# Gated cross-attention and LoRA block: one more tile of quantised rows transposed by the DMA, four more constant products, new engine orders

## The edit

Tile 3's quantised rows are transposed by a DMA issued from SyncE's list (`transpose_rows(3)`, behind W piece 3) in place of `transpose_xq(3)` on TensorE and `transposed_xq(3)` on VectorE. `warm_up(12)` becomes `warm_up(16)`, and the later warm-up calls of 4 and 2 stand elsewhere. The lists of all five engines are in a new order, throughout; the amount of other work stays. The two router loads move from ahead of `load_ctx(7)` to behind W piece 11. An unused function goes. Shown are the first part and the DMA list; what is left out is order alone, of calls that both kernels make.

```diff
--- before.py
+++ after.py
@@ -229,7 +229,7 @@
 
         XD = 2
 
-        XQ_BY_DMA = (4, 5, 6, 7)
+        XQ_BY_DMA = (3, 4, 5, 6, 7)
 
         CORR_FIRST = (3, 4, 5, 6, 7)
 
@@ -320,12 +320,9 @@
                 sp.dma_start(x_sb[:, t % XS, :], x[t // TB, (t % TB) * P:(t % TB + 1) * P, :]).then_inc(x_in[t], 16)
 
             def transpose_rows(t):
-                if t == TB:
-                    for i in XQ_BY_DMA:
-                        if i < TB:
-                            sp.wait_ge(xq_t_in[i], 16)
                 sp.wait_ge(xq_rows_ready, 2 * (t + 1))
-                sp.wait_ge(att_done[t - TB], NH)
+                if t >= TB:
+                    sp.wait_ge(att_done[t - TB], NH)
                 sp.dma_start_transpose(xq_t[:, t % TB, :, :], xq_rows(t)).then_inc(xq_t_in[t], 16)
 
             def transpose_high(t):
@@ -385,66 +382,67 @@
             load_x_half(0)
             load_x_half(1)
             load_ctx(0)
+            load_x(1)
             load_ctx(1)
-            load_x(1)
             load_ctx(2)
             load_x(2)
             load_ctx(3)
+            load_ctx(4)
             load_x(3)
-            load_ctx(4)
             load_ctx(5)
             load_ctx(6)
-            load_router()
             load_ctx(7)
             load_piece(0)
-            load_piece(8)
+            load_piece(1)
             load_piece(4)
-            load_piece(1)
             load_piece(2)
-            load_bias()
             load_piece(3)
+            transpose_rows(3)
             load_piece(5)
             load_piece(9)
+            load_piece(7)
+            load_piece(6)
             load_x(4)
+            load_piece(8)
+            load_bias()
+            load_x(5)
+            load_piece(10)
             load_piece(11)
+            load_router()
             load_x(6)
-            load_piece(10)
-            load_piece(6)
-            load_piece(7)
             transpose_high(2)
-            load_x(5)
             transpose_low(2)
+            load_ctx(8)
             transpose_high(3)
             transpose_low(3)
-            load_ctx(8)
             load_ctx(9)
             load_ctx(10)
+            load_ctx(12)
             load_ctx(11)
-            load_ctx(12)
             load_ctx(13)
+            load_ctx(15)
             load_ctx(14)
-            load_ctx(15)
             store(0, 0)
             store(0, 1)
+            load_x(7)
...
@@ -647,9 +641,9 @@
 
 
             quantise_ctx(0)
-            quantise_ctx(1)
             centre_x(0, 0)
             centre_x(0, 1)
+            quantise_ctx(1)
             quantise_ctx(2)
             quantise_ctx(3)
             centre_x(1)
@@ -667,47 +661,47 @@
             normalised(0, 0)
             normalised(0, 1)
             xt_high(0, 0)
+            xt_high(0, 1)
             piece_high(5)
-            xt_high(0, 1)
             piece_high(6)
             piece_high(7)
             normalised(1, 0)
+            normalised(1, 1)
             xt_high(1, 0)
-            normalised(1, 1)
+            xt_high(1, 1)
             high_rows(2)
-            xt_high(1, 1)
+            piece_high(8)
             high_back(2)
-            scaled_bias()
-            high_rows(3)
             add_row_constant(0)
-            piece_high(8)
             piece_high(9)
             piece_high(10)
+            add_row_constant(1)
+            high_rows(3)
+            scaled_bias()
             high_back(3)
-            add_row_constant(1)
+            quantise_ctx(8)
+            piece_high(11)
...
@@ -972,12 +966,12 @@
             gains()
             ln1_coef(0)
             quantise_x(0, 0)
-            centre_ctx(0)
             quantise_x(0, 1)
             ln1_stats(1, 0)
             ln1_stats(1, 1)
             transposed_xq(0, 0)
             transposed_xq(0, 1)
+            centre_ctx(0)
             ln1_coef(1)
             ln1_stats(2, 0)
             quantise_x(1)
@@ -990,145 +984,144 @@
             quantise_x(2)
             ln1_stats(3, 1)
             centre_ctx(6)
+            row_constant(0)
             centre_ctx(7)
             ln1_coef(3)
             quantise_x(3)
             attention_out(0, 0)
             transposed_xq(2)
+            correct_x(0, 0)
             attention_out(0, 1)
-            correct_x(0, 0)
-            transposed_xq(3)
+            ln2_stats(0, 0)
             correct_x(0, 1)
-            ln2_stats(0, 0)
             attention_out(1, 0)
             ln2_stats(0, 1)
             attention_out(1, 1)
             ln2_coef(0)
             correct_x(1, 0)
+            attention_out(2, 0)
+            row_constant(1)
+            attention_out(2, 1)
+            correct_x(1, 1)
             ln2_stats(1, 0)
-            attention_out(2, 0)
-            correct_x(1, 1)
-            attention_out(2, 1)
+            xt_low(0, 0)
             ln2_stats(1, 1)
             correct_x(2, 0)
-            xt_low(0, 0)
...
@@ -1322,40 +1315,39 @@
             pe.wait_ge(consts_set, 4)
             pe.wait_ge(ident_set, 4)
             pe.wait_ge(x0_half, 16)
-            warm_up(12)
+            warm_up(16)
 
 
             transpose_xq(0, 0)
+            transpose_xq(0, 1)
             warm_up(4)
-            transpose_xq(0, 1)
-            warm_up(2)
             column_sum_step(0)
+            column_sum_step(1)
             attend_step(0, 0)
-            column_sum_step(1)
             attend_step(0, 1)
             column_sum_step(2)
             attend_step(0, 2)
+            warm_up(2)
             transpose_xq(1)
+            column_sum_step(3)
             attend_step(0, 3)
-            column_sum_step(3)
             attend_step(1, 0)
             attend_step(1, 1)
             attend_step(1, 2)
+            attend_step(1, 3)
             attend_step(0, 4)
-            attend_step(1, 3)
+            attend_step(1, 4)
             column_sum_step(4)
-            attend_step(1, 4)
+            attend_step(0, 5)
             column_sum_step(5)
-            attend_step(0, 5)
+            attend_step(1, 5)
             attend_step(0, 6)
-            column_sum_step(6)
             attend_step(0, 7)
             transpose_xq(2)
-            attend_step(1, 5)
+            column_sum_step(6)
             column_sum_step(7)
             attend_step(1, 6)
             attend_step(1, 7)
-            transpose_xq(3)
             attend_half(2, 0, 0)
             attend_half(2, 0, 1)
             attend_half(2, 1, 0)
@@ -1369,93 +1361,93 @@
             base_term(0, 0, "hi_hi", 0)
             base_term(0, 0, "hi_lo", 0)
             base_term(0, 0, "hi_hi", 1)
+            base_term(0, 0, "lo_hi", 0)
+            base_term(0, 0, "hi_lo", 1)
             base_term(0, 1, "hi_hi", 0)
-            base_term(0, 0, "hi_lo", 1)
-            base_term(0, 0, "lo_hi", 0)
+            base_term(0, 1, "lo_hi", 0)
             base_term(0, 1, "hi_hi", 1)
             transpose_xhat(1, 0)
+            transpose_xhat(1, 1)
             base_term(0, 0, "lo_hi", 1)
+            base_term(1, 0, "hi_hi", 0)
+            base_term(1, 0, "hi_hi", 1)
             base_term(0, 1, "lo_hi", 1)
-            base_term(1, 0, "hi_hi", 0)
+            base_term(1, 0, "hi_lo", 1)
+            base_term(1, 1, "hi_hi", 0)
+            base_term(1, 1, "hi_hi", 1)
             base_term(1, 0, "hi_lo", 0)
-            transpose_xhat(1, 1)
-            base_term(1, 1, "hi_hi", 0)
-            base_term(0, 1, "lo_hi", 0)
+            base_term(1, 1, "lo_hi", 0)
             base_term(0, 1, "hi_lo", 0)
-            base_term(1, 1, "lo_hi", 0)
-            base_term(1, 0, "hi_hi", 1)
-            base_term(1, 1, "hi_hi", 1)
-            base_term(1, 1, "lo_hi", 1)
...
```

More of the change, by code:

```diff
@@ L392, in _ @@
             load_ctx(3)
+            load_ctx(4)
             load_x(3)
-            load_ctx(4)
             load_ctx(5)
             load_ctx(6)
-            load_router()
             load_ctx(7)
             load_piece(0)
-            load_piece(8)
+            load_piece(1)
             load_piece(4)
-            load_piece(1)
             load_piece(2)
-            load_bias()
             load_piece(3)
+            transpose_rows(3)
             load_piece(5)
             load_piece(9)
+            load_piece(7)
+            load_piece(6)
             load_x(4)
+            load_piece(8)
+            load_bias()
+            load_x(5)
+            load_piece(10)
             load_piece(11)
+            load_router()
             load_x(6)
-            load_piece(10)
-            load_piece(6)
-            load_piece(7)
             transpose_high(2)
-            load_x(5)
             transpose_low(2)
+            load_ctx(8)
             transpose_high(3)
             transpose_low(3)
-            load_ctx(8)
             load_ctx(9)
             load_ctx(10)
+            load_ctx(12)
             load_ctx(11)
-            load_ctx(12)
             load_ctx(13)
+            load_ctx(15)
             load_ctx(14)
-            load_ctx(15)
             store(0, 0)
```

(249 more changed lines are left out.)

## What the kernel has to compute

```python
def block(x, ctx, gx, gf, ...):
    # matmul of the fake-quantised operands: q = clip(round(v / s + z), 0, 255); (q - z) * s
    x = x + tanh(gx) * matmul(fq(ln(x)), fq(ctx))
    y = ln(x)
    base = y @ W.T + b                               # 1024 x 1024
    q = y[:, 179:-1, :].mean(axis=1)
    routing = softmax(q @ router_W.T + router_b)     # 8 experts, one choice of weights a batch
    t = einsum('bsd,erd->bser', y, A)                # rank 16 an expert
    lora = einsum('bser,eor,be->bso', t, B, routing) * 2.0
    return x + tanh(gf) * (base + lora)
```

## Where the time went without the edit

| | |
|---|---|
| median of 3 runs | 167.47 us (166.88 to 168.01) |
| the profiled execution's own time | 167.08 us |
| its span in the profile | 165.0 us |
| TensorE busy | 155.2 us (94%), 728 instructions |
| VectorE busy | 119.8 us (73%) |
| ScalarE busy | 78.5 us (48%) |
| GpSimd busy | 60.2 us (37%) |
| moved by DMA | 26.92 MB, mean 163 GB/s |

### One profiled run, no edit

The page is one execution under the profiler, slowest core; times in us unless marked ns, Lnnn a source line. Parts: engine busy times, 40 slices in busy tenths (PEclk is TensorE's granted clock), DMA queues, the critical chain, the costliest instruction groups (busy, mean ns, idle before and its releaser), DMA issues.

```text
span 165.0 us, 2227 instructions
## 1 busy us (share of the span) xinstructions
PE 155.2 (94%) x728; PEld 110.7 (67%) x728; DVE 119.8 (73%) x223; ACT 78.5 (48%) x89; POOL 60.2 (37%) x51
## 2 busy tenths in 40 slices
PE   0949999999999999999999999999999999999991
PEld 0314454477888887878856744768888878788880
DVE  0878969999888993969999999958988602454012
ACT  3296896856665796899943332305230723000000
POOL 3115539798843781567051000101000298100000
PEclk9987999999999999999999999999999999999999
DMA  5999999990073888462972168060615000017111
GB/s 101 375 417 414 345 369 394 378 377 23 4 191 64 181 296 304 160 210 75 209 228 45 19 191 191 4 127 0 160 38 115 12 0 0 0 66 271 48 64 64
DMA packets 27805, 26.92 MB, mean 163 GB/s; under 512 B 18962, under 2 KB 20242, under 8 KB 27794
## 3 DMA queue, kind: packets, MB, share of 16 engines
q1 hardware_dynamic: 27650, 26.78, 52.4%
q10 hardware_dynamic: 144, 0.00, 0.0%
HBM read 18.39 MB, written 4.19 MB: 137 GB/s over the span
## 4 chain that ended last, share of the span: by engine, by line
PE 78%; SPq 8%; DMA 8%; ACT 2%; issue 0%; DVE 0%; DVEq 0%
PE tr L1271 13%; PE acc L1271 13%; PE acc L1239 8%; PE acc L1241 8%; PE acc L1240 8%; PE acc L1198 7%; DMA w_land<-w_t 5%; SPq L368 4%; DMA w_land<-ctx 3%; PE tr L1241 3%; PE tr L1239 3%; PE tr L1240 3%; PE t_ps L1239 2%; PE t_ps L1240 2%; PE t_ps L1241 2%; PE tr L1198 2%
## 5 line engine op out<-in xcount | busy, mean ns | idle before, releaser
L506 POOL TENSOR_TENSOR x_sb<-x_sb,gbias 128x1024 f32<-128x1024 f32 x8 | 19.5, 2447 | 17.3 <-ACT x_sb L627 17.3
L730 DVE BATCH_NORM_STATS2 stats<-x_sb 128x6 f32<-128x512 f32 x32 | 21.6, 684 | 0.4
L499 POOL TENSOR_TENSOR w_lo<-w_land,w_hi 128x1024 fp32r<-128x1024 f32 x8 | 19.0, 2389 | 2.9 <-ACT w_hi L584 2.9
L1239 PE MATMUL acc<-w_hi,xt_hi 128*128 128x512 f32 x48 | 19.2, 400 | 0.0
L1198 PE MATMUL acc<-ctx_q,xq_t 128*128 128x512 f16 x80 | 18.8, 380 | 0.0
L1240 PE MATMUL acc<-w_lo,xt_hi 128*128 128x512 f32 x48 | 18.7, 390 | 0.0
L1241 PE MATMUL acc<-w_hi,xt_lo 128*128 128x512 f32 x48 | 18.7, 390 | 0.0
L481 POOL TENSOR_TENSOR rstd<-var_eps,neg_half 128x1 f32<-128x1 f32 x8 | 5.3, 666 | 32.9 <-DVE var_eps L827 32.8
L621 ACT ACTIVATE xt_hi<-raw 128x1024 fp32r<-128x1024 f16 x6 | 6.4, 1062 | 21.5 <-DMA raw<-raw 21.5
L1198 PEld LDWEIGHTS acc<-ctx_q,xq_t 128*128 128x128 f16 x80 | 7.5, 98 | 9.1 <-issue 1.4
L476 POOL TENSOR_TENSOR rstd<-var_eps,neg_half 128x1 f32<-128x1 f32 x8 | 5.7, 709 | 20.4 <-DVE var_eps L747 20.4
(11 more groups left out here) (123 smaller groups left out, 348.0 us busy)
## 6 DMA issues: line engine op xcount, KB each, us to landing
w_land<-ctx SPq DMA_DIRECT2D x8, 512.0 KB, 8.5
w_land<-w_t SPq DMA_DIRECT2D x8, 512.0 KB, 7.9
raw<-ctx SPq DMA_DIRECT2D x8, 512.0 KB, 4.9
out<-x_sb SPq DMA_DIRECT2D x15, 256.0 KB, 2.4
x_sb<-x SPq DMA_DIRECT2D x7, 512.0 KB, 8.6
x_sb<-x SPq DMA_DIRECT2D x2, 256.0 KB, 3.6
a_land<-a_t SPq DMA_DIRECT2D x2, 256.0 KB, 8.3
gbias<-bias SPq DMA_DIRECT2D x1, 512.0 KB, 8.8
```

The lines of the kernel that those rows point to most:

```text
L499: nc.gpsimd.tensor_tensor(pieces[i][2], piece_raw(i), pieces[i][1].bitcast(F32), ALU.subtract).then_inc(w_lo_done, 1)
L506: nc.gpsimd.tensor_tensor(x_sb[:, t % XS, :], x_sb[:, t % XS, :], gbias[:, :], ALU.add).then_inc(xb_ready, 1)
L730: return nc.vector.bn_stats(stats[:, i, h, :], x_sb[:, t % XS, h * 512:(h + 1) * 512])
L1239: nc.tensor.matmul(dst, lhs_hi, rhs_hi, start=first, stop=False)
```

## Forecast, written ahead of the run

TensorE was taken as the bound from 14 us. Ahead of the first product with w_hi, 0.3 + 0.7 + 0.5 = 1.5 us, and some 0.3 us behind it, turned 167.5 into 165.7 us, range 163.8 to 168.3.

## Measured

Change in run time: -0.5%.

The kernel after took 166.60 us (median of 20 runs, 165.99 to 168.03) against 167.45 us before: ratio 0.995, 95% interval 0.9937 to 0.9964. That is 0.85 us, where 1.8 us were forecast. The profiled execution's span went from 165.0 to 164.0 us; TensorE is busy for 154.4 us in place of 155.2, with 724 instructions in place of 728 (8 transposes fewer, 4 constant products more).

The account below looks back on a forecast made before the run.

Parts of the forecast that it names:

- the stage: The stretch ahead of the first product with w_hi at 34.14 us, where the change's main gain was expected: 1.5 us.
- From 14 us on TensorE is the bound, so the gain lies ahead of the first product with w_hi.: TensorE has work nearly throughout from 14 us; new orders behind 34 us win only some tenths.
- the new orders behind it: Reordered work behind the first product with w_hi, from about 34 us: some 0.3 us won.
- The DMA's transpose of tile 3 wins 0.5 us.: Tile 3, before the normalised rows: DMA takes about 3.0 us, lands near 28, products due near 28.3; 0.5 us won.
- the sentence on the other side: Tile 3's DMA transpose queues behind W, lands near 32.5 us, TensorE stands 4 us: about 170 us; slower by over 1%: 0.18.
- The terms on the winning side: Tile 3 loses 8 transposes (0.62 us of TensorE) and a 0.68 us copy on busy VectorE: 0.5 us.
- Sixteen constant products give 0.3 us.: At the start, sixteen end near 9.3 us, halving TensorE's 2.12 us gap; ctx rows still limit, so only 0.3 us.
- The router's loads moved away give 0.7 us.: Router loads no longer precede the last ctx rows; ScalarE's chain then sets the last ctx tile, about 0.7 us earlier.

## Review

### Why the prediction was wrong

The prediction had the stage right and the sign right, but gave 1.8 us and a time of 165.7 us where 0.85 us came, 166.6 us. The step that failed is tile 3. The main cause of the missing gain: the DMA's transpose of tile 3 landed 4.94 us after its issue, so that TensorE stood idle for 0.99 us, and what the new front of the kernel had won was half given back. With tile 3's products reading tile 2's rows, so that this wait is gone and all other work stays, the kernel took 165.87 us (ratio 0.9906), as good as the time forecast. That the late landing costs the time is shown; why the transpose needed 4.94 us and not 3.0 stays open.

Point by point:

- **"From 14 us on TensorE is the bound, so the gain lies ahead of the first product with w_hi."** Right for the most part. With the wait for tile 3 taken away the first product with w_hi started 1.04 us earlier and the last product of the kernel 1.02 us earlier: what is won or lost in front arrives at the end. Between before and after the first product with w_hi moved by 0.65 us and the last by 1.01 us, so the new orders behind it are worth 0.36 us by the two traces (0.3 was forecast); no run isolated them.
- **"The DMA's transpose of tile 3 wins 0.5 us."** Wrong, in sign. With TensorE transposing tile 3 again the kernel took 166.15 us, ratio 0.9922 (0.9908 to 0.9936) against 0.9950 (0.9937 to 0.9964): the DMA's transpose cost 0.47 us by the ratios, whose intervals lie 0.0001 apart. Two terms were mis-sized. I took 3.0 us for the transpose from the page's median, which is made of four later transposes, of 77.8 to 94.1 us (and 24.5 plus 3.0 is 27.5 us, where I wrote 28). Here it was issued at 24.25 us, with W loads still running at 387 GB/s, and took 4.94 us. The issue time (24.5 forecast) and the time when its products came due (28.3 forecast, 28.24 measured) were right, so what the landing lacked beyond 28.24 us went into the wait one to one. And TensorE's eight transposes were priced by their busy time, 0.62 us; by their starts they held TensorE for 0.45 us. I named a late landing in the sentence on the other side, by queueing behind W pieces and with a wait of 4 us; the wait was 1 us. Of the queueing little is borne out: with one 512 KB load less ahead the transpose took 4.0 us, and with ScalarE's old order put back (and twelve constant products) it took 4.7 us, though nothing was ahead of it and the DMA engines had moved nothing for 2 us.

  The terms on the winning side weren't empty. The copy that VectorE no longer makes, and its new order, brought the first normalised rows from 31.58 to 29.31 us, and TensorE's wait for them, 0.38 us in the kernel before, is gone.
- **"Sixteen constant products give 0.3 us."** The clock did stay up (1.00 where it had been 0.86 and 0.71), but not through the four extra products: with twelve the clock was 1.00 as well and the kernel took 166.34 us, ratio 0.9945. The sixteen also ended later than the 9.3 us forecast: the first transposes started at 10.13 us, though the first rows were ready at 8.78 us; with twelve they started at 9.20 us. It is ScalarE's new order, tile 0 of x ahead of the second ctx tile, that brings the first rows 1.6 us earlier (8.06 in place of 9.68 us) and closes the gap. With that order put back (and twelve products) TensorE idled 1.99 us, the clock fell to a mean of 0.57 at 12 to 16 us, products started 0.43 us apart in place of 0.22, and tile 2's transposes came 1.70 us later than with twelve products alone. In that kernel the second ctx tile also arrived later than in the kernel before, and the old order with sixteen products was not run, so whether sixteen would have kept the clock there isn't shown. The Trainium skill, "TensorE: Matmul & The Clock Gate", Part 1, describes such a gate with two levels, 1.2 and 2.4 GHz, set by how busy the array is, and the spacings of 0.43 and 0.22 us fit its two levels.
- **"The router's loads moved away give 0.7 us."** The last ctx tile was quantised 1.1 us earlier (20.68 to 19.56 us), but TensorE had products enough to hide most of that. With the loads put back the kernel took 166.85 us, ratio 0.9977: 0.45 us, with intervals that overlap by 0.0002, and by the traces mostly because tile 3's transpose then started 0.67 us later and TensorE's wait for it grew from 0.99 to 1.56 us. I had counted an earlier input as earlier work without asking whether TensorE was waiting for it.

By the two traces the products of tile 2 start 1.23 us earlier: 0.46 us are the eight transposes that left, and the rest is work that TensorE did earlier, at 12 to 16 us at the full granted clock. About 0.6 us of it is lost by the time of the first product with w_hi: 0.99 us of new wait less the 0.38 us of old wait that went.

### What to carry to other kernels

Before a transpose goes from TensorE to the DMA, price its landing in the stretch where it is issued, not by the median of the kernel: ask what else the DMA engines do then, ahead of it and beside it, and when its reader comes due. An engine's own short operations are priced by the distance of their starts, and only an input for which the bound engine waits is worth bringing forward. In lists of fixed order a load or a step can't be moved by itself: one 512 KB load behind the transpose cost 3.2 us over the kernel after by the medians, since another engine's list stopped at it.

### What the runs showed of the hardware that I had not expected

- One transpose of 128 x 1024 f16 loads the DMA engines heavily for little data: alone, in the kernel before, a share of 1.12 at 211 GB/s (90 to 91 us), and in the kernel after, amid W loads, 1.53 at 48 GB/s in the microsecond from 26 us, against 1.05 at 387 GB/s for W at 24 us. The stretch of 24 to 30 us moved 225 GB/s, where the kernel before moved 387. From issue to landing it took 3.0 to 4.9 us, and 4.7 us even where nothing was ahead of it.
- A VectorE instruction of one column can take eleven times its usual time: `q_bias`, 0.20 to 0.22 us in the kernels before and after, took 2.31 us (23.37 to 25.68) while GpSimd's 128 x 1024 subtraction ran from 23.14 to 25.66 us. With twelve constant products alone it took 0.99 us for tile 1 (11.62 to 12.61) beside a GpSimd step of 11.07 to 12.61 us. The Trainium skill, "SBUF — State Buffer", "Who interferes with whom", says that a VectorE instruction with two SBUF inputs contends with a GpSimd instruction that reads SBUF, and that the port pair they share is an exclusive lock; the two ends, 0.02 us apart in the one case and equal in the other, agree with that.
- The two small router loads held the queue that issues them for long when they stood among the first large loads: the issue of the second took 7.06 us in the kernel before and 6.51 us with the loads put back.
